# Memory stage of a fused network: projections four units ahead, turning and Gram matrix in the second half of the slot

## The edit

The slot loop starts one slot earlier. A slot now projects unit n+4 and turns and multiplies unit n+3, while the substitution still works on unit n+2. The projections go into the first half of TensorE's slot, turning and Gram matrix into the second. The second half of the Gram matrix goes to the banks A in place of Bk. The SyncE queue now takes, in each slot, the inverses, the token loads and then the decays of the next unit; the wait for the substitution ahead of the load of Ab falls away, since the inverses ahead of it wait for the same. VectorE interleaves masks, keys and queries in a new order and normalises the next unit's input within the slot. ScalarE's evictions follow TensorE's new order (not shown).

```diff
-                if g:
-                    sp.wait_ge(s["sub"], SUB * g)
                 sp.dma_start(Ab[:], at[g % 2].rearrange("i h s t -> (i h) s t")).then_inc(s["ai"], 16)
 
...
             tokens(1)
             sp.wait_ge(s["c"], 4)
-            for n in range(-3, NU):
-                if on(n + 2):
-                    decays_out(n + 2)
-                if on(n + 5):
-                    tokens(n + 5)
+            for n in range(-4, NU):
                 if on(n + 2):
                     inverses_in(n + 2)
+                if on(n + 6):
+                    tokens(n + 6)
+                if on(n + 3):
+                    decays_out(n + 3)
...
 
-            for n in range(-3, NU):
-                g, p = n + 2, n + 3
+            for n in range(-4, NU):
+                g, p = n + 2, n + 4
...
-            for n in range(-3, NU):
-                m, w, g, p = n, n + 1, n + 2, n + 3
-                if on(p):
-                    inputs(p)
+            inputs(0)
+            for n in range(-4, NU):
+                m, w, g, p = n, n + 1, n + 3, n + 4
                 if on(m) and m >= Q:
                     residual(m)
-                if on(g):
-                    decays(g, 0)
-                    decays(g, 1)
                 if on(p):
                     sums(p, 0, 0, 0, "vk")
                 if on(m) and m < NU - Q:
...
                 if on(p):
+                    keys(p)
                     sums(p, 1, 1, 2, "vq")
-                    keys(p)
-                    queries(p)
+                if on(g):
+                    decays(g, 0)
                 if on(w):
                     if w:
                         dve.wait_ge(s["u2"], 4 * w)
                     newton(w, "x2", Bk, W1, "w2")
                 if on(p):
+                    queries(p)
                     lengths(p)
+                if on(g):
+                    decays(g, 1)
+                if on(p):
                     sums(p, 2, 0, 6, "vv")
                     unit_keys(p)
+                if on(p + 1):
+                    inputs(p + 1)
+                if on(p):
                     values(p)
...
             def turn_keys(g):
                 pe.wait_ge(s["kd"], g + 1)
                 for f in range(2):
-                    pe.wait_ge(s["sq"], 6 * g + 5 + f)
+                    if on(g + 1):
+                        pe.wait_ge(s["sq"], 6 * (g + 1) + 1 + f)
+                    else:
+                        pe.wait_ge(s["sq"], 6 * g + 5 + f)
...
             def turn_inputs(p):
                 pe.wait_ge(s["xf"], p + 1)
                 if p:
-                    pe.wait_ge(s["qts"], 2 * p - 1)
+                    pe.wait_ge(s["sq"], 6 * p - 1)
...
-                    pe.wait_ge(s["qts"], 2 * p)
+                    pe.wait_ge(s["sq"], 6 * p)
...
                     pe.wait_ge(s["hs"], 3 * p + 3)
+                elif i == 1 and p:
+                    pe.wait_ge(s["qts"], 2 * (p - 1) + f + 1)
...
-                            last = mm((Bk if q else Ck)[rows(i), e, r * P:(r + 1) * P], t[:, 0, rows(i)], t[:, :, rows(i)],
+                            last = mm((A if q else Ck)[rows(i), e, r * P:(r + 1) * P], t[:, 0, rows(i)], t[:, :, rows(i)],
...
-            for n in range(-3, NU + 1):
-                m, w, g, p = n, n + 1, n + 2, n + 3
-                rhs = None
+            for n in range(-4, NU):
+                m, w, g, p = n, n + 1, n + 3, n + 4
+                left = AP_[:, w % 3, :, 0, :]
                 if on(m):
                     pe.wait_ge(s["w2"], 2 * m + 2)
                     pe.wait_ge(s["u1s"], 2 * m + 2)
+                    pe.wait_ge(s["gr"], 4 * min(m + 3, NU))
                     within(A, W1, U1, 0, "u2")
-                if on(g):
-                    turn_keys(g)
+                if on(p):
+                    turn_inputs(p)
...
-                    if m:
-                        pe.wait_ge(s["ys"], m)
                     if m >= Q:
                         predict(m)
-                if on(g):
-                    turn_queries(g)
-                    gram(g, 0)
-                if on(p):
-                    turn_inputs(p)
+                if on(p):
+                    hidden(p)
                 if on(m):
...
-                if on(g):
-                    gram(g, 1)
+                if on(p):
+                    project(p, 0, KEYS, 0)
                 if on(m):
                     pe.wait_ge(s["dd"], 4 * m + 2)
                     within(A, U2, rhs, 1, "dd")
-                if on(p):
-                    hidden(p)
-                if on(g):
-                    pe.wait_ge(s["gr"], 4 * g + 2)
-                if on(m) and m >= Q:
-                    recall(m, 0)
-                if on(p):
-                    project(p, 0, KEYS, 0)
+                    pe.wait_ge(s["gr"], 4 * min(m + 3, NU) - 2)
+                    if m >= Q:
+                        recall(m, 0)
+                if on(p):
+                    project(p, 0, KEYS, 1)
...
                 if on(g):
-                    pe.wait_ge(s["gr"], 4 * g + 4)
+                    turn_keys(g)
                 if on(m) and m < NU - Q:
                     update(m)
-                if on(p):
-                    project(p, 0, KEYS, 1)
                 if on(w):
-                    left = AP_[:, w % 3, :, 0, :]
                     pe.wait_ge(s["ui%d" % (w % 2)], 32 * NBLK * (w // 2 + 1))
                     within(A, left, T0[:, w % 2, :, :], 0, "x1")
-                if on(p):
-                    project(p, 1, QUERIES, 0)
+                if on(g):
+                    turn_queries(g)
...
                 if on(p):
-                    project(p, 1, QUERIES, 1)
+                    project(p, 1, QUERIES, 0)
...
                 if on(p):
-                    project(p, 2, VALUES, 0)
+                    project(p, 1, QUERIES, 1)
...
-                if on(p):
-                    project(p, 2, VALUES, 1)
+                if on(g):
+                    if on(m):
+                        pe.wait_ge(s["ys"], m + 1)
+                    gram(g, 0)
                 if on(w):
                     pe.wait_ge(s["x2"], 4 * w + 2)
                     within(Bk, left, T1, 1, "x2")
+                if on(p):
+                    project(p, 2, VALUES, 0)
+                if on(g):
+                    if on(w):
+                        pe.wait_ge(s["u1s"], 2 * w + 2)
+                    gram(g, 1)
+                if on(p):
+                    project(p, 2, VALUES, 1)
```

More of the change, by code:

```diff
@@ L1588, in decays @@
                     v.copy_predicated(o, all_heads(upper[:], 3),
-                                      (Bk if q else Ck)[:, e, 0:HF].rearrange("p (h t) -> p h t", t=P)).then_inc(s["gr"], 1)
+                                      (A if q else Ck)[:, e, 0:HF].rearrange("p (h t) -> p h t", t=P)).then_inc(s["gr"], 1)
             def state(m):
@@ L1860, in squares @@
                 A_(sq[:, buf, c], J[:, f, 0:HF], ACT.Square).then_inc(s["sq"], 1)
-            for n in range(-3, NU):
-                m, w, g, p = n, n + 1, n + 2, n + 3
+            for n in range(-4, NU):
+                m, w, g, p = n, n + 1, n + 3, n + 4
+                if on(p):
+                    act.wait_ge(s["xt"], p + 1)
+                    if p:
+                        act.wait_ge(s["pj"], 6 * p)
+                    A_(x0[:], J[:, 0, 0:P], ACT.Identity, scale=lin[:, 0, 0:1], bias=lin[:, 0, 1:2]).then_inc(s["xs"], 1)
+                    A_(xk[0:64, :, :], J[0:64, 0, P:2 * P].rearrange("p (a t) -> p a t", a=1).broadcast_to([64, 3, P]),
+                       ACT.Identity, scale=lin[0:64, 1, 0:1], bias=lin[0:64, 1, 1:2]).then_inc(s["xs"], 1)
                 if on(m):
@@ L1869, in _ @@
                         A_(of(U2, e), bank(A, e), ACT.Copy).then_inc(s["u2s"], 1)
+                if on(p):
+                    act.wait_ge(s["hd"], p + 1)
+                    for i in range(3):
+                        A_(xk[64:64 + MOD, i, :], J[64:64 + MOD, 1, i * P:(i + 1) * P], ACT.Gelu,
+                           bias=mbias[64:64 + MOD, i:i + 1]).then_inc(s["hs"], 1)
+                    if p:
+                        act.wait_ge(s["kd"], p)
+                        act.wait_ge(s["ss"], 3 * p)
+                    squares(p, 0, KEYS, 0, 0)
+                if on(m):
+                    act.wait_ge(s["dd"], 4 * m + 4)
+                    if m:
+                        act.wait_ge(s["ot"], 4 * m)
+                        act.wait_ge(s["su"], 4 * min(m, NU - Q))
+                    for e in range(2):
+                        A_(of(D, e), bank(A, e), ACT.Copy).then_inc(s["dds"], 1)
+                if on(p):
+                    squares(p, 0, KEYS, 1, 0)
+                if on(m):
+                    act.wait_ge(s["ot"], 4 * m + 4)
+                    if m:
+                        act.wait_ge(s["yo"], m)
+                    for i in range(2):
+                        A_(oT[:, :, i, :], bank(Ck, i), ACT.Copy).then_inc(s["ots"], 1)
                 if on(g):
@@ L1881, in _ @@
```

(9 more changed lines are left out.)

## What the kernel has to compute

```python
xn = _ln(x, ln_in_g, ln_in_b)
k = xn @ Wk.T + 0.1 * _modifier(xn, km_w1, km_b1, km_w2, km_b2)
v = xn @ Wv.T + 0.1 * _modifier(xn, vm_w1, vm_b1, vm_w2, vm_b2)
q = xn @ Wq.T + 0.1 * _modifier(xn, qm_w1, qm_b1, qm_w2, qm_b2)
# each normed per head (64 wide), then with time first
def step(M, kvq):
    k_t, v_t, q_t = kvq
    out_t = jnp.einsum('bhdk,bhk->bhd', M, q_t)
    kn = k_t / (jnp.linalg.norm(k_t, axis=-1, keepdims=True) + 1e-06)
    pred = jnp.einsum('bhdk,bhk->bhd', M, kn)
    surprise = pred - v_t
    coef = pred + lr[None, :, None] * surprise
    M_new = M - jnp.einsum('bhd,bhk->bhdk', coef, kn)
    return (M_new, out_t)
M_final, outs = jax.lax.scan(step, M0, (k_s, v_s, q_s))
```

## Where the time went without the edit

| | |
|---|---|
| median of 3 runs | 2494.95 us (2492.28 to 2496.93) |
| profiled execution, its own time | 2489.24 us |
| span of the profile | 2487.5 us |
| TensorE busy in the span | 1795.5 us (72%) |
| VectorE / ScalarE / GpSimd busy | 1000.5 (40%) / 659.7 (27%) / 730.8 us (29%) |
| mean granted TensorE clock | 0.872 of full speed |

### Its profile

The page is one execution under the profiler, slowest core; times in us unless marked ns, Lnnn a source line. Parts: engine busy times, 40 slices in busy tenths (PEclk is TensorE's granted clock), DMA queues, the critical chain, the costliest instruction groups (busy, mean ns, idle before and its releaser), DMA issues. The chain is left out here.

```text
span 2487.5 us, 48035 instructions
## 1 busy us (share of the span) xinstructions
PE 1795.5 (72%) x18350; PEld 1294.0 (52%) x18351; DVE 1000.5 (40%) x1967; ACT 659.7 (27%) x1348; POOL 730.8 (29%) x1081
## 2 busy tenths in 40 slices
PE   0879999975099998035778787777787786545993
PEld 0646556554077776023555565555565556433552
DVE  0137667564023332544444444444444441441222
ACT  0115445431011111022333333333333331211220
POOL 7010000001600000745463646364546452022003
PEclk9999999985599999567888989998989897857997
DMA  4000000007211111300101010111111101701002
GB/s 146 3 14 1 0 0 0 0 1 186 71 34 36 36 36 51 109 7 16 25 16 25 17 25 17 23 20 23 19 24 18 23 16 19 195 19 40 25 26 63
DMA packets 196500, 88.66 MB, mean 36 GB/s; under 512 B 136276, under 2 KB 185844, under 8 KB 196084
## 3 DMA queue, kind: packets, MB, share of 16 engines
q1 hardware_dynamic: 171796, 61.73, 10.9%
q0 software_dynamic: 8320, 15.35, 2.1%
q10 hardware_dynamic: 16224, 9.30, 1.3%
HBM read 52.61 MB, written 31.31 MB: 34 GB/s over the span
## 5 line engine op out<-in xcount | busy, mean ns | idle before, releaser
L1457 POOL TENSOR_TENSOR m_sm<-m_sm,half 128x12 f32<-128x12 f32 x96 | 220.1, 2294 | 25.3 <-DVE m_sm L1531 13.3
L1529 DVE TENSOR_REDUCE m_sm<-m_sq 128x12 f32<-128x768 f32 x72 | 68.2, 948 | 292.6 <-ACT m_sq L1860 292.6
L1475 POOL TENSOR_TENSOR m_Ub<-m_Ub,m_prod 96x15 f32<-96x15 f32 (+4 forms) x360 | 153.0, 425 | 28.2
L949 PE MATMUL e_pH<-e_w,e_xT 97*128 (+1 forms) x440 | 153.7, 492 | 0.7 <-DVE e_xT L995 0.7
L545 PE MATMUL aS<-kz,qT 128*128 128x384 f32 x384 | 139.7, 513 | 13.5 <-DVE h L489 12.0
L1027 POOL DMA_INDIRECT cb_y<-ys,pos x48 | 51.1, 1064 | 330.1 <-PEq L1034 315.8
L1687 PE MATMUL m_pJ<-m_wa,m_x 128*128 128x384 f32 x288 | 132.9, 544 | 15.0 <-ACT m_xk L1898 15.0
L1467 POOL TENSOR_TENSOR m_Ub<-m_eye 96x256 f32<-96x256 f32 x24 | 14.6, 609 | 417.6 <-DMA m_Ab<-m_at 417.6
L1708 PE MATMUL m_pA<-m_U,m_W 64*64 64x64 f32 x2304 | 103.1, 246 | 44.1 <-DVE m_W L1606 43.7
L612 ACT ACTIVATE pm<-aS,mx 128x384 f32<-128x384 f32 x192 | 111.5, 581 | 81.4 <-DVE mx L463 72.7
L1859 ACT ACTIVATE m_zc<-m_pJ 128x384 f32<-128x384 f32 x144 | 70.5, 490 | 218.8 <-PE m_pJ L1688 218.8
(11 more groups left out here) (327 smaller groups left out, 3648.3 us busy)
## 6 DMA issues: line engine op xcount, KB each, us to landing
f_w<-in_e1w SPq DMA_DIRECT2D x24, 384.0 KB, 16.0
xs<-zero SPq DMA_DIRECT2D x7, 768.0 KB, 9.4
e_w<-in_e0w SPq DMA_DIRECT2D x8, 672.0 KB, 20.3
e_x<-xs SPq DMA_DIRECT2D x55, 96.0 KB, 1.9
ys<-e_y ACTq DMA_DIRECT2D x55, 96.0 KB, 1.6
e_w<-in_e0w SPq DMA_DIRECT2D x8, 576.0 KB, 22.3
m_at<-m_AP SPq DMA_DIRECT2D x192, 12.0 KB, 1.6
m_U<-m_ut SPq DMA_DIRECT2D x192, 12.0 KB, 1.8
```

The lines of the kernel that those rows point to most:

```text
L949: last = nc.tensor.matmul(pH[:, s, f, 0:HF], xT[0:KT + c, s, c, :], w1[0:KT + c, c, ds(e, 1), f * HF:(f + 1) * HF].rearrange("p a f -> p ( ...
L1457: gp.tensor_tensor(sm[:, p % 2, row + 1, :], sm[:, p % 2, row, :], power[:, 0:H], ALU.pow).then_inc(s[done], 1)
L1475: gp.tensor_tensor(Ub[:, 0:j + 1, j + 1:BLK], Ub[:, 0:j + 1, j + 1:BLK], o, ALU.subtract).then_inc(s["sub"], 1)
```

## Forecast, written ahead of the run

The prediction took a closed loop of GpSimd and the SyncE queue, not TensorE, to bound the memory stage. 2495 + 22 (token loads) + 10 (head) = 2527 us, range 2502 to 2545, chance of slower 0.78.

## Timing with the edit

Change in run time: +1.1%.

The changed kernel takes 2519.46 us (median; 2515.14 to 2523.48) against 2493.67 us before (four runs each): a ratio of 1.0112, with a 95% interval of 1.0092 to 1.0132, so 26 us slower. The profiled execution took 2515.14 us, its span is 2513.4 us, 25.9 us longer than before.

The account below looks back on a forecast made before the run.

Parts of the forecast that it names:

- loop of GpSimd and the SyncE queue: Memory stage: substitution, inverses out and back, next decays out, next substitution; bounds the stage at 41.0 us per period and stays.
- The token loads on the loop: SyncE queue: token loads now stand between inverses and decays, 1.13 us in about 20 of 23 periods, +22 us.
- A substitution shorter by some 3 us: GpSimd, strongest way to a faster kernel: 23 periods give back 1.9 us each, about 2461 us; chance of faster 0.14.
- The head: Start of the stage: first Gram matrix follows most of the second unit's projections, a quarter of a period, +10 us, estimated.
- The tail as before: End of the stage: what lies behind the last substitution was to stay as before, adding no time.

## Review

### Why the prediction was right, and which of its terms were not

The prediction gave 2527 us and the kernel took 2519.5 us: slower, as said. The main cause is the one that it named, two token loads put on the loop of GpSimd and the SyncE queue: with these loads moved back alone the changed kernel took 2497.4 us, 22.1 us less. That the sum came as close as 8 us is in part luck, since other terms missed and cancelled.

**The loop of GpSimd and the SyncE queue bounds the stage: right.** The prediction read the period before as 21.5 us of substitution, 10.9 us of queue until the loads of the inverses are issued, and 8.6 us until the next substitution starts. In the changed kernel the inverses of one unit still stand ahead of the decays of the next in the queue, and the loop is the same. In the slots read the decays are ready 17.3 us before they are issued, where it had been 1.6 us; TensorE's freedom to finish the Gram matrix early came to nothing. With only the queue's order changed so that the decays go first, the changed kernel took 2466.5 us, 53 us less.

The Trainium skill, in DMA: Bandwidth & Descriptors, section "Anatomy of one DMA — SWDGE (gpsimd) path", says that DMA engines do not wait on semaphores: the wait happens at the issuing sequencer, ahead of dispatch. The trace agrees for SyncE's queue: the decays, which stand in the program behind the wait for the substitution, were ready and yet waited for 17.3 us.

**The token loads on the loop, 1.13 us in some 20 periods, +22 us: right, and the main cause.** With the loads moved behind the decays and nothing else altered, the changed kernel took 2497.4 us, 22.1 us less and not distinguishable from before; putting the loads on the loop alone in the kernel before made it 26 to 29 us slower (2520.8 us; ratio 1.0103, 1.0066 to 1.014). So of the 26 us that the change lost, 22 are the place of two small loads in a queue. TensorE's granted clock does not explain them: it was 0.872 of full speed before and 0.856 in the changed kernel, but 0.861 in the changed kernel with the loads moved back, which is as fast as before, and 0.865 in the kernel before with the loads put on the loop, which is as slow as the change (profiled executions).

The period grew by only 0.42 us, because the rest of the change shortened it: without the token loads on the loop it is 40.91 us against 41.61 before. In those two kernels the mean substitution (3rd to 21st) took 21.43 against 21.80 us, issuing the loads of the inverses 7.97 against 8.69 us; the other terms grew by 0.4 us together. The prediction had taken these terms as fixed. Why they shrank was not tried. A substitution shorter by some 3 us, which the prediction named as the way to a faster kernel, did not come: in the changed kernel it took 21.28 us, 0.5 less than before.

**The head, +10 us: mis-sized.** It was called a quarter of a period. Measured, the fill, from the stage's first input to the third substitution, grew by 28.8 us: the first substitution starts 21.0 us later behind the first input (61.9 us against 40.9), and the two periods behind it take 7.8 us more. In program order the second unit's inputs, projections and the square roots for its keys and queries, which GpSimd computes, now stand ahead of the last of the first unit's masks, and not just some projections on TensorE. Letting the first unit alone go early gave back only 3.9 us (2515.6 us; the intervals of the two kernels overlap): the second substitution then waited 5.53 and 3.48 us for roots of the fourth unit.

**The tail as before: nearly right behind the last substitution, but the end of the stage ahead of it was left out.** From the last substitution's start to the last output it is 49.1 us against 51.5, 2.4 less. The drain as a whole, from the 22nd substitution to the last output, shrank by 14.3 us. Projections end one slot earlier, so the 23rd substitution has no roots between its steps any more. It took 21.5 us before; after the change it and the last one take 11.9 us each:

```profile
2066.88 0.61 POOL L1465 TENSOR_TENSOR m_Ub<-m_eye 96x256 f32<-96x256 f32 x1 [16.42 <-DMA m_Ab<-m_at]
...
2078.14 0.61 POOL L1476 COPY m_Tb<-m_Ub 96x256 f32<-96x256 f32 x1
...
2097.52 0.61 POOL L1465 TENSOR_TENSOR m_Ub<-m_eye 96x256 f32<-96x256 f32 x1 [18.77 <-DMA m_Ab<-m_at]
...
2108.80 0.61 POOL L1476 COPY m_Tb<-m_Ub 96x256 f32<-96x256 f32 x1
```

Starting this pipeline one slot earlier ended its first stage one slot earlier as well. What the change does without the token loads on the loop is read from the changed kernel with them moved back: against the kernel before, its fill is 27.4 us longer, its 19 steady periods are 13.3 us shorter together (19 x 0.70) and its drain is 11.8 us shorter. That comes to +2 us, and that is why it times like the kernel before. So the sum came close through misses that cancelled: the head was put 19 us too low, and the shorter drain (14.3) and the shorter periods (13.3), 28 us together, were left out.

**Why the freed decays give less than a full period even when they go first.** With the decays put first in the queue I had expected a period of 33 to 37 us; on average it was 40.12. A second closed chain, from one unit's input over its projections and three roots to the next unit's input, is 41.07 us long in the slot read. In that slot TensorE is busy for 35.9 us, where I had counted on 33, so TensorE's own work leaves little room below the 41. The first four of the 19 steady periods take 36.6 us on average and the other fifteen 41.07. The step falls where TensorE begins to read the state: from there on it runs 590 matmuls per slot instead of 494. How much of the step is these matmuls and how much the lower clock told of below was not separated. Breaking one loop of 42 us shows the next of 41.

### What to carry to other kernels

Before moving work so that a result is ready earlier, follow it to the queue that takes it on: where the next instruction there waits for something later, the result gains nothing, and an issue put between that wait and the next link of the loop can cost its full issue time each round (here 1.13 us, 20 times; the steady period changed by 1.12 us in one kernel and 1.42 in the other). Put loads that nobody waits for behind the loop's last link in the queue. And look for the second closed chain before counting on the gain of breaking the first: here it was 1 us shorter (41.07 against 42.0).

### What the runs showed of the hardware that was not expected

TensorE's granted clock. In the changed kernel with the decays put first in the queue, every slot from the tenth unit's input on has a stretch of some 13 us at about half the full clock, the 1.2 GHz level, and the rest near 2.4 GHz. The windows of one such slot and of the next one's beginning (us from the start, length, busy us and instructions of TensorE, its weight loads, VectorE, ScalarE and GpSimd, granted clock, DMA share, GB/s):

```profile
1557.40:1570.50 13.10, 12.45 (x138) 7.96 (x140) 4.12 (x6) 3.63 (x9) 7.62 (x15) 0.51 0.28 43
1570.50:1598.50 28.00, 23.49 (x460) 17.81 (x454) 14.64 (x28) 10.97 (x24) 13.63 (x22) 0.98 0.06 11
1598.50:1612.00 13.50, 12.89 (x154) 8.41 (x156) 4.09 (x5) 3.86 (x10) 6.95 (x15) 0.53 0.27 43
```

Just before the third stretch TensorE had stood for 0.56 and 2.56 us within 4 us, waiting for masks and for the next input. In the 13.5 us that follow it is busy for 12.89 us and works at half speed, in the middle of the second chain; at the full clock these would take up to 6 us less, an estimate from that row. It was not tried. In the kernel before, a slot that followed a wait of TensorE of 3.99 us was granted 0.92 throughout:

```profile
1597.30:1616.00 18.70, 16.11 (x346) 12.22 (x346) 6.15 (x13) 7.37 (x17) 3.35 (x5) 0.92 0.21 28
1616.00:1638.00 22.00, 16.15 (x245) 11.72 (x244) 11.51 (x21) 7.13 (x16) 17.23 (x31) 0.92 0.06 15
```

The Trainium skill, in TensorE: Matmul & The Clock Gate, section "Part 1: The HAM clock gate", describes a gate on the array's clock with a half-rate and a full-rate state, set by how busy the engine has been; the two levels of these rows, 0.51 and 0.98, agree with it.

The second was the price of issuing: eight transfers of 12 KB each took the queue 3.68 to 4.98 us in the rows shown, 0.46 to 0.62 us apiece, so the 24 issues between the end of a substitution and the start of the next (inverses back, decays out) take 12.4 of 42.0 us in the slot shown of the changed kernel (3.70 + 3.81 + 4.90).
